# The last mixture-of-experts layer: from every expert on every token to each token's two experts, in 31 tiles of 128 slots

### What is the reference?

```python
logits = xt @ Wr.T + bias                      # 1024 x 16
probs = softmax(logits)
topk_val, topk_idx = top_k(probs, 2)
w = topk_val / (sum(topk_val) + 1e-9)
g = einsum("th,ehi->tei", xt, Wg)              # 256 -> 128, 16 experts
u = einsum("th,ehi->tei", xt, Wu)
y = einsum("tei,eih->teh", silu(g) * u, Wd)    # 128 -> 256
routed = einsum("tke,tk,teh->th", one_hot(topk_idx, 16), w, y)
shared = silu(xt @ sWg) * (xt @ sWu) @ sWd
out = x + routed + shared                      # xt = layernorm(x)
```

### Which lines change?

The shared expert is computed as before. Of the 16 experts each now has one tile of 128 slots, and 15 further tiles are handed out at run time to experts with more than 128 choices. Three matrix products with one-hot matrices give each choice its place and each slot its token. GpSimd gathers the token rows of the 31 tiles from a DRAM copy of `xn`; for each tile TensorE transposes the rows and multiplies by the up, gate and down weights of one expert. ScalarE stores each tile's result to DRAM. After all 31 stores GpSimd gathers, for each of the eight token tiles, the two result rows of every token, and VectorE adds them with their weights. All 16 experts' weights are loaded at the start of the phase, those of the 15 further tiles once their owners are known.

The diff, its added lines cut to the core (the removed lines are those of the kernel shown above; `hot`, `place`, `start` and the other small tiles are 128 x 128 elements or fewer):

```diff
@@ -2294,6 +2294,9 @@
 E1 = 16
 I1 = 128
 W_EPS = 1e-9
+NOVER = T // P - 1
+NMORE = (2 * T + E1 * (P - 1)) // P - E1
+NSLOT = E1 + NMORE
...
     def __init__(self, m):
         self.gate = m.sb("last_gate", [P, KD, E1])
         self.bias = m.sb("last_bias", [P, E1])
+        self.up = m.sb("last_up", [P, 2, NSLOT + 1, KD, I1])
+        self.dn = m.sb("last_dn", [I1, NSLOT + 1, D])
         self.routed = m.sem("last_routed")
+        self.shared = m.sem("last_shared")
+        self.fixed = [m.sem(f"last_fixed{i}") for i in range(E1 // 2)]
+        self.more = [m.sem(f"last_more{i}") for i in range(NMORE)]
+    def first_in(self, sp, wr_t, bias, shared):
         sp.dma_start(self.gate[:, :, :], wr_t.rearrange("(k p) e -> p k e", p=P)).then_inc(self.routed, 16)
         sp.dma_start(self.bias[:, :], bias.partition_broadcast(P)).then_inc(self.routed, 16)
+        for n, w in enumerate(shared[0:2]):
+            sp.dma_start(self.up[:, n, NSLOT, :, :], w.rearrange("(k p) i -> p k i", p=P)).then_inc(self.shared, 16)
+        sp.dma_start(self.dn[:, NSLOT, :], shared[2]).then_inc(self.shared, 16)
+    def fixed_in(self, sp, i, wg, wu, wd):
+        e = 2 * i
+        for n, w in enumerate((wg, wu)):
+            sp.dma_start(self.up[:, n, e:e + 2, :, :], w[e:e + 2].rearrange("e (k p) i -> p e k i", p=P)
+                         ).then_inc(self.fixed[i], 16)
+        sp.dma_start(self.dn[:, e:e + 2, :], wd[e:e + 2].rearrange("e i d -> i e d")).then_inc(self.fixed[i], 16)
+    def more_in(self, sp, i, e, wg, wu, wd):
+        for n, w in enumerate((wg, wu)):
+            mine = w.rearrange("e d i -> (e d) i")[bass.ds(e * D, D), :]
+            sp.dma_start(self.up[:, n, E1 + i, :, :], mine.rearrange("(k p) i -> p k i", p=P)).then_inc(self.more[i], 16)
+        mine = wd.rearrange("e i d -> (e i) d")[bass.ds(e * I1, I1), :]
+        sp.dma_start(self.dn[:, E1 + i, :], mine).then_inc(self.more[i], 16)
...
+        hot_c = m.sb("hot_c", [P, NR, P], BF16)
+        hot_e = m.sb("hot_e", [P, NR, NSLOT], BF16)
+        hot_id = m.sb("hot_id", [P, NR, 2, NSLOT], BF16)
...
+        rows = m.sb("rows", [P, NSLOT, D])
+        xt = [m.sb(f"xt{i}", [P, KD, P]) for i in range(3)]
...
+        back = [(xn[:, n // 2, :], xn_flat[:, n // 2 * D:(n // 2 + 1) * D])[n % 2] for n in range(NR)]
...
         @block.sync
         def _(sp):
+            last.first_in(sp, wr_t, bias, shared)
+            for i in range(E1 // 2):
+                last.fixed_in(sp, i, wg, wu, wd)
+            sp.wait_ge(owner_s, 1)
+            for i in range(NMORE):
+                e = sp.value_load(owner[0:1, i:i + 1], min_val=0, max_val=E1 - 1)
+                last.more_in(sp, i, e, wg, wu, wd)
             for i in range(4):
+                sp.wait_ge(x_s, 2 * i + 2)
                 sp.dma_start(out[:, 2 * i:2 * i + 2, :], x[:, 2 * i:2 * i + 2, :]).then_inc(stored, 16)
             sp.wait_ge(stored, 64)
...
+            pool.wait_ge(sent_x, 64)
+            pool.wait_ge(tok_s, 1)
+            for j in range(NSLOT):
+                pool.indirect_dma_start(rows[:, j, :], None, xn_dram,
+                                        bass.IndirectOffsetOnAxis(ap=tok[:, j:j + 1], axis=0)).then_inc(got[j], 16)
+            pool.wait_ge(kept, 16 * NSLOT)
+            flat = slot_i[:, :, :].rearrange("p t r -> p (t r)")
+            for n in range(NR):
+                pool.indirect_dma_start(back[n], None, y_dram,
+                                        bass.IndirectOffsetOnAxis(ap=flat[:, n:n + 1], axis=0)).then_inc(came[n], 16)
...
+            norm_turn(0)
+            norm_turn(1)
+            logits(0)
+            norm_turn(2)
+            logits(1)
+            pe.wait_ge(last.shared, 48)
+            shared_up(0, 0)
+            norm_turn(3)
+            logits(2)
+            logits(3)
+            shared_up(0, 1)
+            shared_up(1, 0)
+            shared_up(1, 1)
+            pe.wait_ge(chosen_s, 1)
+            pe.matmul(pos_ps[:, :, :], before[:, :], chosen[:, :, :], start=True, stop=False, skip_group_check=True)
+            for t in range(TT - 1):
+                mm = pe.matmul(pos_ps[:, t + 1:TT, :], ones[:, :], chosen[:, t:t + 1, :].broadcast_to([P, TT - 1 - t, E1]),
+                               start=False, stop=(t == TT - 2), skip_group_check=True)
             for t in range(TT):
+                mm = pe.matmul(tot_ps, ones[:, :], chosen[:, t, :], start=(t == 0), stop=(t == TT - 1), skip_group_check=True)
+            mm.then_inc(tot_mm, 1)
+            shared_down(0)
+            shared_down(1)
+            for n in range(NR):
+                pe.wait_ge(hot_s, n // (NR // 2) + 1)
+                mm = pe.matmul(inv_ps.rearrange("c a e -> c (a e)"), hot_c[:, n, :], hot_id[:, n, :, :].rearrange("p a e -> p (a e)"),
+                               start=(n == 0), stop=(n == NR - 1), skip_group_check=True)
+            mm.then_inc(inv_mm, 1)
+            shared_down(2)
+            shared_down(3)
+            def turn(j):
+                pe.wait_ge(got[j], 16)
+                if j >= 2:
+                    pe.wait_ge(xt_c, j - 1)
+                else:
+                    pe.wait_ge(sh_s, 2)
                 for k in range(KD):
+                    mm = pe.transpose(xt_ps[j % 2][:, k * P:(k + 1) * P], rows[:, j, k * P:(k + 1) * P], ident[:, :])
+                mm.then_inc(xt_mm, 1)
+            def up(j):
+                if j >= E1:
+                    pe.wait_ge(last.more[j - E1], 48)
+                elif j % 2 == 0:
+                    pe.wait_ge(last.fixed[j // 2], 48)
+                pe.wait_ge(xt_c, j + 1)
+                if j >= 2:
+                    pe.wait_ge(h_s, j - 1)
+                for n in range(2):
+                    for k in range(KD):
+                        mm = pe.matmul(gu_ps[j % 2][:, n, :], last.up[:, n, j, k, :], xt[j % 3][:, k, :],
+                                       start=(k == 0), stop=(k == KD - 1), skip_group_check=True)
+                mm.then_inc(gu_mm, 1)
+            def down(j):
+                pe.wait_ge(h_s, j + 1)
+                if j >= 3:
+                    pe.wait_ge(y_c, j - 2)
+                else:
+                    pe.wait_ge(xs_s, 4)
+                pe.matmul(y_ps[j % 3], h[j % 2][:, :], last.dn[:, j, :], start=True, stop=True, skip_group_check=True
+                          ).then_inc(y_mm, 1)
+            turn(0)
+            turn(1)
+            up(0)
+            for j in range(NSLOT):
+                if j + 2 < NSLOT:
+                    turn(j + 2)
+                if j + 1 < NSLOT:
+                    up(j + 1)
+                down(j)
...
         @block.scalar
         def _(act):
             for i in range(4):
+                act.wait_ge(xn_s, 2 * i + 2)
+                act.dma_start(xn_rows[:, 2 * i:2 * i + 2, :], xn[:, 2 * i:2 * i + 2, :]).then_inc(sent_x, 16)
                 act.wait_ge(turn_mm, i + 1)
+                act.copy(xn_t[:, :, 2 * i * P:(2 * i + 2) * P], turned[i]).then_inc(turn_c, 1)
+            act.wait_ge(low_s, 1)
+            act.activation(prob[:, :, :], logit[:, :, :], ACT.Exp).then_inc(exp_s, 1)
+            for c in range(2):
+                act.wait_ge(sgu_mm, c + 1)
+                act.activation(act_s[:, c, :], sgu[c][:, 0, :], ACT.Silu).then_inc(ssilu_s, 1)
+            def silu(j):
+                act.wait_ge(gu_mm, j + 1)
+                if j >= 2:
+                    act.wait_ge(h_s, j - 1)
+                act.activation(act_g[j % 2][:, :], gu_ps[j % 2][:, 0, :], ACT.Silu).then_inc(silu_s, 1)
+            def keep(j):
+                act.wait_ge(y_mm, j + 1)
+                act.copy(rows[:, j, :], y_ps[j % 3]).then_inc(y_c, 1)
+            def send(j):
+                act.wait_ge(y_c, j + 1)
+                act.dma_start(y_dram[j * P:(j + 1) * P, :], rows[:, j, :]).then_inc(kept, 16)
+            for j in range(NSLOT):
+                silu(j)
+                if j:
+                    keep(j - 1)
+                    send(j - 1)
+            keep(NSLOT - 1)
+            send(NSLOT - 1)
...
+            def leader(r, of):
+                then(dve.tensor_reduce(best[:, r, :], of, AX.X, ALU.max))
+                then(dve.tensor_tensor(equal[:, :, :], of, across(best[:, r, :]), ALU.is_equal))
+                then(dve.tensor_tensor(key[:, :, :], equal[:, :, :], along(after_e), ALU.mult))
+                then(dve.tensor_reduce(key_top[:, :], key[:, :, :], AX.X, ALU.max))
+                then(dve.tensor_tensor(hot[:, r, :, :], key[:, :, :], across(key_top[:, :]), ALU.is_equal))
...
+            dve.wait_ge(lg_mm, 4)
+            then(dve.tensor_tensor(logit[:, :, :], lg_ps, along(last.bias[:, :]), ALU.add))
+            then(dve.tensor_reduce(top_l[:, :], logit[:, :, :], AX.X, ALU.max))
+            dve.tensor_tensor(logit[:, :, :], logit[:, :, :], across(top_l[:, :]), ALU.subtract).then_inc(low_s, 1)
+            dve.wait_ge(exp_s, 1)
+            then(dve.tensor_reduce(total[:, :], prob[:, :, :], AX.X, ALU.add))
```

(201 more changed lines are left out.)

143 lines of the change are left out of this document (53 added, 90 removed).

### What did one profiled run look like?

The page is one execution under the profiler, slowest core; times in us unless marked ns, Lnnn a source line. Parts: engine busy times, 40 slices in busy tenths (PEclk is TensorE's granted clock), DMA queues, the critical chain, the costliest instruction groups (busy, mean ns, idle before and its releaser), DMA issues. The chain is left out here.

```text
span 1829.9 us, 38644 instructions
## 1 busy us (share of the span) xinstructions
PE 1551.1 (85%) x14453; PEld 1076.4 (59%) x14453; DVE 1169.9 (64%) x2403; ACT 854.3 (47%) x2385; POOL 734.5 (40%) x1054
## 2 busy tenths in 40 slices
PE   5988961588436889999999999999999899859998
PEld 2543340355313667776777777677767667745565
DVE  6884149322555678777877878787787676425444
ACT  3335840222024665666566566656665665311111
POOL 6001000565114265656646665565566366320000
PEclk9999985699767999999999999999999999869999
DMA  7000022273723445456454545555555462220111
GB/s 236 0 2 3 1 84 60 85 212 107 227 47 81 108 131 142 127 136 168 114 155 135 152 122 164 150 128 133 145 157 129 124 165 85 61 64 29 41 35 49
DMA packets 226824, 196.43 MB, mean 107 GB/s; under 512 B 87250, under 2 KB 203858, under 8 KB 224592
## 3 DMA queue, kind: packets, MB, share of 16 engines
q1 hardware_dynamic: 218768, 180.35, 36.0%
q0 software_dynamic: 3456, 9.43, 1.7%
q10 hardware_dynamic: 4416, 4.20, 0.7%
HBM read 121.79 MB, written 72.03 MB: 106 GB/s over the span
## 5 line engine op out<-in xcount | busy, mean ns | idle before, releaser
L1673 PE MATMUL d_big<-all_xn_t,all_w 128*128 128x512 f32 x512 | 264.7, 650 | 27.7 <-DVE d_conv L1891 21.4
L1891 DVE SCALAR_TENSOR_TENSOR d_conv<-d_big,all_cw,d_conv 128x1023 f32<-128x1023 f32 (+2 forms) x192 | 245.4, 1278 | 50.6 <-ACT d_conv L2055 48.1
L2241 POOL TENSOR_TENSOR d_y<-d_y,all_xn 128x256 f32<-128x256 f32 x128 | 96.9, 757 | 183.3 <-DVE d_y L2032 151.5
L1673 PEld LDWEIGHTS d_big<-all_xn_t,all_w 128*128 128x128 f32 x512 | 98.1, 207 | 119.5 <-issue 96.8
L2155 ACT COPY d_ys<-d_big 128x128 f32<-128x128 f32 x256 | 61.0, 266 | 199.3 <-PE d_big L1824 140.3
L1862 PE MATMUL d_big<-all_wo,d_yt 128*128 128x256 f32 x512 | 127.8, 395 | 12.7 <-DVE d_yt L1961 12.7
L1795 PE MATMUL d_big<-all_w,all_xn_t 128*128 128x256 f32 x512 | 124.3, 386 | 0.0
L2405 PE MATMUL e_gu<-all_xn_t,all_last_up 128*128 128x512 f32 x272 | 122.1, 602 | 0.0
L1935 DVE SCALAR_TENSOR_TENSOR d_AI<-d_big,d_b_col,d_decay 128x256 f32<-128x256 f32 x256 | 105.7, 474 | 24.2 <-PE d_big L1686 19.8
L1862 PEld LDWEIGHTS d_big<-all_wo,d_yt 128*128 128x128 f32 x512 | 98.2, 199 | 26.1 <-issue 13.3
L1795 PEld LDWEIGHTS d_big<-all_w,all_xn_t 128*128 128x128 f32 x512 | 93.5, 190 | 18.5 <-issue 7.2
(11 more groups left out here) (377 smaller groups left out, 3709.1 us busy)
## 6 DMA issues: line engine op xcount, KB each, us to landing
turned_kq_scratch<-d_turned SPq DMA_DIRECT2D x32, 512.0 KB
d_kq_tok<-turned_kq_scratch SPq DMA_DIRECT2D x128, 128.0 KB
turned_v_scratch<-d_vs SPq DMA_DIRECT2D x16, 1024.0 KB
d_vs<-turned_v_scratch SPq DMA_DIRECT2D x64, 256.0 KB
grouped_y_scratch<-d_yx SPq DMA_DIRECT2D x32, 512.0 KB
d_yx<-grouped_y_scratch SPq DMA_DIRECT2D x128, 128.0 KB
all_w<-in_L_attn_W_qkvz SPq DMA_DIRECT2D x16, 768.0 KB
l_hold<-in_L_ffn_gate_up_proj SPq DMA_DIRECT2D x48, 192.0 KB
```

Source lines behind the costliest of these rows:

```text
L1673: mm = pe.matmul(big[0][:, c, :], w_sb[par][:, k, n * DK:(n + 1) * DK], xn_t[:, k, c * 512:(c + 1) * 512], start=(k == 0), stop=(k == KD - 1))
L1891: dve.scalar_tensor_tensor(conv[:, sh:T], src[:, 0:T - sh], cw[:, bass.ds(g, 1), COLUMN_OF[j], 3 - sh], conv[:, sh:T], ALU.mult, ALU.add). ...
L2241: pool.tensor_tensor(part, part, zs[:, t, :], ALU.mult).then_inc(s["yg_s"], 1)
```

### How long did it take before?

| | |
|---|---|
| time, median of 3 runs | 1809.76 us (1809.5 to 1817.97) |
| span of the profiled execution | 1829.9 us |
| last phase in that execution | from 1630.9 us to the end |
| PE busy over the span | 1551.1 us (85%) |
| DVE, ACT, POOL busy | 1169.9, 854.3, 734.5 us |
| last phase: PE busy, granted clock, 1640.0 to 1647.2 us | 6.99 of 7.20 us, 0.50 |
| last phase: PE busy, granted clock, 1670.4 to 1811.0 us | 140.60 of 140.60 us, 1.00 |
| layer 0, router: PE busy, granted clock, 320 to 338 us | 3.81 of 18.00 us, 0.50 |
| layer 0, experts: PE busy, granted clock, 350 to 420 us | 55.57 of 70.00 us, 0.90 |
| store of `out`, issued on SyncE | four pieces, the first at 1823.93 us |

### What was predicted before the run?

TensorE, busy without a gap, bounds the last phase: 165 us of routed passes go, while routing, tiles and a serial tail come on the path, ending near 1779 against 1829.9 us; 51 us saved, 1760 us predicted, between 1746 and 1778.

### Faster or slower?

Faster: a run takes 4.0% less time than it did.

The changed kernel takes 1739.7 us (median of 4 runs, 1734.57 to 1746.47) against 1810.49 us. The ratio is 0.9601, 95% interval 0.957 to 0.9631: 70.8 us less. The forecast was 1760 us, between 1746 and 1778.

The account below looks back on a forecast made before the run.

Parts of the forecast that it names:

- 16 routed passes: Last phase: 16 passes over 1024 tokens at 10.32 us each, 165 us, all on the path and taken away.
- The tile loop: Last phase, after the first rows land: 31 tiles in about 71 us plus 2 us for clock, ending near 1748 us.
- the head up to the first gather: Start of the last phase: logits end near 1648 us, 24 us of routing follow, first gather starts near 1672 us.
- the tail: After the tiles, serial: copy and store 3 us, 16 gathers 20 us, landing 3 us, last addition and store 4.5 us.
- The pace of the tiles: Tile loop: 12 instructions a tile at layer 0's 0.183 us each, so 2.3 us a tile.
- a lower clock: Tile loop: 2 us more for the lower clock after the routing.
- the gathers keep ahead: Tile loop: row gathers, one per 1.25 us with the pause between two, stay ahead of the tiles.
- The routing: Before the tiles: on the path, about 24 us from the logits' end near 1648 us to the first gather.
- The small VectorE steps: Routing, behind the logits: some 35 dependent VectorE steps at about 0.3 us.
- The two one-hot builds with their companions: Routing on VectorE: two builds of 1.6 us each with small companions, 6 us together.
- The rest of the 24 us: Routing: the exponential, the position products and the inverse products, making up the about 24 us with the VectorE work.
- The rival of the forecast: Tile loop: a tile's chain doesn't overlap its neighbours; 4.1 us a tile, 56 us more, 1816 us; no separate chance given.

### Why the direction was right and the time too high

**What is removed: right.** The forecast took 16 routed passes of 10.32 us off the path, 165 us, since TensorE ran them without a gap. With these passes alone taken out of the kernel before, the time fell from 1806.8 to 1646.1 us and the last phase from 199.0 to 36.0 us. This is the main cause of the gain: 163.0 us of last phase go, and the 127.4 us phase of the changed kernel is 91.4 us longer than those 36.0 us. The difference, 71.6 us, is the measured gain of 70.8 us.

**What is added: 20 us too much was forecast**, 148 us for the phase where 127.4 us were taken. The tile loop was forecast 12 us too long, the head up to the first gather 7 us, the tail 2 us.

**The pace of the tiles, forecast 2.3 us, was the wrong step.** The forecast took the pace of a tile from layer 0's experts, 600 instructions in 110 us or 0.183 us each, times 12. That stretch was not limited by TensorE: from 370 to 390 us of the profile before, TensorE was busy 16.71 of 20 us and started 105 matmul instructions; from 430 to 450 us, when it was busy all the time, it started 147, which is 0.136 us each. That execution also took unusually long there: in the profile after, the same code took 86 us. At 0.136 us a tile of 12 instructions takes 1.63 us, the pace seen in the loop. That the two agree so closely is in part luck, because the mixes differ: layer 0's up and gate products have 96 moving columns and a tile's have 128, and down products with 256 columns are 24% of the one and 17% of the other. The loop took 61.2 us where the forecast had 73 us, 71 us of it for 31 tiles and 2 us for a lower clock. The tiles by themselves take 50.5 us, and the clock rose to 1.00 as the loop began. The Trainium skill, on the page "TensorE: Matmul & The Clock Gate", section "LDWEIGHTS (loading the stationary operand)", gives the load of P columns as P / 1.2 ns; for 128 columns that is an estimate of 107 ns. The spacing in the trace is near it: the eight up and gate instructions of a tile take 0.89 us up to the next group, 0.111 us each, and the weight-load row is busy 9.35 of 10 us, though single load records of this group last 0.19 us. But the moving columns alone would give the same spacing, as a quarter of the 0.43 us that an instruction with 512 columns cost. Which of the two sets the pace is not shown.

**What kept the loop above 50.5 us was not in the forecast.** It said that the gathers keep ahead and named no cost for the weights of the 15 further tiles. In the first profile of the changed kernel the DMA engines were full from 1646 to 1686 us with row gathers, result stores and 5.9 MB of weights, and TensorE waited for rows and then for late weight sets. With these loads left out the loop took 52.7 and 52.8 us in two profiles, with them 61.2, 59.3 and 58.1 us in three. Between the medians of the kernels on one chip the difference was only 2.1 us, within the scatter, so this wait is real in the profiles but its typical size is not settled. With the same bytes loaded earlier the wait at the end was gone, and one of 2.4 us came at the start. The loop's 10.7 us beyond 50.5 us, of which some 2 us also stand without the loads, hid half of the error in the pace: with the pace alone put right, the sum would have come to about 1739 us, the measured time, by luck. The Trainium skill's page "DMA: Bandwidth & Descriptors", section "Queues, rings and completion order", says that each DMA engine takes turns between the queues that it has work for. The landing times fit: a row gather took 8.3 us to land beside the weight loads and 3.9 us without them (medians), though the gather's own 0.95 us on GpSimd did not change.

**The routing, forecast 41 us from the start of the phase to the first gather, took 34.2 us**, 33.0 us of it to the token indices. The logits ended at 16.1 us, near the forecast (17 us). The steps behind them took 17 us instead of 24 us. The small VectorE steps are not the reason: 35 at 0.3 us were forecast, 10.5 us, and they took 11.3 us: there were some 40 of them and the shared expert's product in between, and many took 0.2 us or less. The two one-hot builds with their companions took 4.6 us instead of 6 us, because a build took 1.22 us instead of 1.63 us. The rest of the 24 us, 7.5 us for the exponential, the position products and the inverse products, was the term too large: 1.0 us of these lay on the path, 0.3 us for the exponential and 0.6 us for the inverse products. The position products ran on TensorE from 1629.7 us, while VectorE formed the routing weights.

**The tail: right.** Store, 16 gathers one behind the other, landing, addition and output store were forecast at 30.5 us and took 28.4 us. With the 16 gathers left out and the additions fed from SBUF the tail took 11.6 us. The rival of the forecast, that a tile's chain would not overlap with its neighbours and cost 4.1 us a tile, did not come about: TensorE had no idle time between tiles while data was there, at 1.63 us a tile.

### What carries over to other kernels?

Take the pace of an engine from a stretch in which the profile shows it full, and count instructions in it; a stretch between first and last start also holds the waits of whatever limited it. A sparse form is worth the removed passes minus a head (from the start of the phase to the first gather, here 34 us, part of which the layer had anyway) and a tail (results back to tokens, here 28 us), so these two are priced first, as serial chains. When one profile stands well above the timed median, compare the start of the changed stretch in several profiles before any part of the difference is given to the change.

### What did the runs show of the hardware?

- A float32 matmul instruction with 128 moving columns costs TensorE 0.111 us in a row of eight, where the one with 512 columns cost 0.43 us (6.87 us for 16): four times fewer columns for 3.9 times less time. A tile's full sequence with its down products still averages 0.136 us an instruction.
- The granted clock stood at 0.50 from 1632 to 1645 us; before it fell, TensorE had been busy 2.20 of the 4 us from 1628 to 1632 us. It stood at 0.50 again from 1697 to 1703 us, after TensorE had been busy 1.69 of the 4 us from 1692 to 1696 us. There the wait for late weights cost more than its idle time: a group of eight up and gate instructions behind such a wait took 2.07 us, and 1.16 us in the second profile of the same kernel, where the clock stayed at 1.00 although TensorE was busy only 4.98 of the 8 us from 1694 to 1702 us.
- An issue of a weight load by SyncE took 0.38 us when the loop began and 1.90 us, once 6.85 us, when the DMA engines were full. The last of the 15 sets was so issued only at 1693.4 us.
